# Masked keys filled with the mean of the unmasked ones in a two-layer cross-attention kernel, and masks made by GpSimd

## The diff under test

In the first cross attention the 64 bias matmuls of a block and the bias row go. VectorE instead makes an inverted mask and the count of unmasked keys, multiplies the keys' inverse deviations by the mask, so that masked keys scale to zero, and sums each chunk as it scales it; GpSimd then adds the mean of the unmasked keys at the masked ones (two passes for each of four chunks of 128 x 512), and ScalarE finishes each chunk behind that. A masked key then scores no more than the largest unmasked one, so the maxima stay. The mask of the next block is loaded in the middle of a block. In the second cross attention GpSimd makes the next block's row mask, one query tile at a time, as its last reader is done. The diff, cut to its core (renamed and renumbered semaphores left out):

```diff
...
-    VAR_AFTER, INVERSE_AFTER, SPREAD_AFTER = 8, (9, 10), 11
+    MASK_AFTER, VAR_AFTER, INVERSE_AFTER, SPREAD_AFTER = 3, 8, (9, 10), 11
+    INVERTED = 5
+    NKEYS, KSUMS, KMEANS = m.small[:, 248:249], m.small[:, 250:250 + DC], m.small[:, 254:254 + DC]
...
             load_context(0, m.CTV, values_context)
+            if whole:
+                with sp.If(nb > 1):
+                    wait_alone(sp, inverse_ready, INVERTED + B)
+                    load_mask(1)
...
                 with sp.If(i + 1 < nb):
-                    wait_alone(sp, bias_ready, i + 1 + B)
-                    load_mask(i + 1)
+                    if not whole:
+                        wait_alone(sp, bias_ready, (i + 1) * NQ + B)
+                        load_mask(i + 1)
                     wait_alone(sp, k_projected, i * NK + NK + DC + B)
                     with sp.If(i + 2 < nb):
                         load_context(i + 2, m.CT, context_loaded)
                     keep_values(i, 0)
                     keep_values(i, 1)
+                    if whole:
+                        with sp.If(i + 2 < nb):
+                            wait_alone(sp, inverse_ready, (i + 1) * INVERTED + INVERTED + B)
+                            load_mask(i + 2)
                     for c in range(DC - 1):
                         keep_keys(i + 1, c)
...
                         last = t.matmul(m.pair[(2 * at + half) % 3][:, e, k0:k1], QF[rows(g), c, q * P:(q + 1) * P],
-                                        m.KF[rows(g), c, k0:k1], start=True, stop=not whole)
-                    if not whole:
-                        last.then_inc(scores_ready, 1)
-                if not whole:
-                    return
-                if k == 0:
-                    pe.wait_ge(bias_ready, i + 1 + B)
-                for half in range(2):
-                    for e in range(2):
-                        g = 2 * half + e
-                        last = t.matmul(m.pair[(2 * at + half) % 3][:, e, :], m.PICK[rows(g, 4), :], m.KEYROW[rows(g, 4), :],
-                                        start=False, stop=True)
+                                        m.KF[rows(g), c, k0:k1], start=True, stop=True)
                     last.then_inc(scores_ready, 1)
...
             def finish_keys(j, c, free):
-                act.wait_ge(scores_taken, (B if free is None else spread_pair(free)) + c // 2 + 1)
+                act.wait_ge(keys_filled, j * DC + c + 1 + B)
                 act.wait_ge(keys_stored[c], j * 16 + B)
...
                 query_roots(0)
+                squared_query(2)
                 finish_keys(0, 0, None)
-                finish_keys(0, 1, None)
-                finish_keys(0, 2, None)
-                squared_query(2)
-                finish_keys(0, 3, None)
                 finish_query(0)
                 finish_query(1)
                 squared_query(3)
+                finish_keys(0, 1, None)
                 query_roots(2)
+                finish_keys(0, 2, None)
+                finish_keys(0, 3, None)
                 finish_query(2)
                 finish_query(3)
...
                     values(i, 0)
                     values(i, 1)
                     if norm:
-                        for c in range(DC - 1):
-                            finish_keys(i + 1, c, i)
+                        finish_keys(i + 1, 0, i)
                     values(i, 2)
-                    count_one(3)
+                    if norm:
+                        finish_keys(i + 1, 1, i)
                     values(i, 3)
                     if norm:
-                        finish_keys(i + 1, DC - 1, i)
+                        finish_keys(i + 1, 2, i)
+                        finish_keys(i + 1, 3, i)
+                    count_one(3)
...
         def gpsimd(pool):
             g = nc.gpsimd
+
+            def fill_keys(j):
+
+                wait_alone(pool, mean_ready, j + 1 + B)
+                for c in range(DC):
+                    wait_alone(pool, keys_filled, j * DC + c + B)
+                    g.tensor_scalar(m.FILL, m.MASKED, KMEANS[:, c:c + 1], None, ALU.mult).then_inc(filling, 1)
+                    wait_alone(pool, filling, j * DC + c + 1 + B)
+                    g.tensor_tensor(m.KW[:, c, :], m.KW[:, c, :], m.FILL, ALU.add).then_inc(keys_filled, 1)
+
+            if whole:
+                fill_keys(0)
...
+            def row_bias(j, free, q):
+
+                if q == 0:
+                    pool.wait_ge(mask_loaded, j * 16 + 16 + B)
+                pool.wait_ge(mask_summed, free * NQ + q + 1 + B)
+                wait_alone(pool, scores_taken, first_pair(free) + 2 * (order.index((DC - 1) * NQ + q) + 1))
+                g.tensor_scalar(m.MB[:, q, :], m.MI[:, q, :], 1.0, m.RN[:, q:q + 1], ALU.is_equal, ALU.mult).then_inc(bias_ready, 1)
+
+            if not norm and not begun:
                 for c in range(DC):
-                    pool.wait_ge(k_read, j * NK + c + 1 + B)
-                    pool.wait_ge(keys_stored[c], j * 16 + B)
-                    if free is not None:
-                        pool.wait_ge(scores_ready, chunk_scored(free, c))
-                    pool.sem_inc(UNWAITED[0], 1)
-                    g.tensor_copy(m.KF[:, c, :], m.KW[:, c, :]).then_inc(keys_final, 1)
-
-            if not norm and not begun:
-                copy_keys(0, None)
+                    copy_keys(0, None, c)
             if not norm:
 
                 def body(i):
                     with pool.If(i + 1 < nb):
-                        copy_keys(i + 1, i)
+                        for c in range(DC - 1):
+                            copy_keys(i + 1, i, c)
+                        for q in range(NQ if L.row_mask else 0):
+                            row_bias(i + 1, i, q)
+                        copy_keys(i + 1, i, DC - 1)
+
+                active_loop(pool, nb, body)
+            if whole:
+
+                def body(i):
+                    with pool.If(i + 1 < nb):
+                        fill_keys(i + 1)
...
                 v.reciprocal(s, s).then_inc(inverse_ready, 1)
-
-            def scale(before, at):
+                if part == INVERTED - 2:
+                    dve.wait_ge(bias_ready, j + 1 + B)
+                    dve.wait_ge(inverse_ready, j * INVERTED + INVERTED - 1 + B)
+                    v.tensor_tensor(m.RSTD, m.RSTD, m.KM[:, 0:KB], ALU.mult).then_inc(inverse_ready, 1)
+
+            def scale(j, before, pairs):
 
                 for half in range(2):
-                    dve.wait_ge(scores_ready, before + 2 * at + half + 1)
-                    s = m.KW[:, 2 * half:2 * half + 2, :]
-                    v.tensor_tensor(s, s, m.pair[(2 * at + half) % 3], ALU.mult).then_inc(scores_taken, 1)
-
-            def row_bias(i):
-
-                if not isinstance(i, int):
-                    dve.wait_ge(scores_taken, first_pair(i))
-                    dve.wait_ge(mask_summed, i * NQ + B)
-                dve.wait_ge(mask_loaded, i * 16 + 16 + B)
+                    dve.wait_ge(scores_ready, before + half + 1)
+                    for e in range(2):
+                        c = 2 * half + e
+                        last = v.tensor_tensor_reduce(m.KW[:, c, :], m.KW[:, c, :], pairs[half][:, e, :], 1.0, 0.0,
+                                                      ALU.mult, ALU.add, KSUMS[:, c:c + 1])
+                    last.then_inc(scores_taken, 1)
+                dve.wait_ge(scores_taken, before + 2)
+                v.tensor_scalar(KMEANS, KSUMS, NKEYS, None, ALU.mult).then_inc(mean_ready, 1)
+
+            def first_row_bias():
+
+                dve.wait_ge(mask_loaded, 16 + B)
                 for q in range(NQ):
-                    last = v.tensor_scalar(m.MB[:, q, :], m.MI[:, q, :], 1.0, m.RN[:, q:q + 1], ALU.is_equal, ALU.mult)
-                last.then_inc(bias_ready, 1)
-
-            def key_bias(i):
-
-                if not isinstance(i, int):
-                    dve.wait_ge(scores_taken, first_pair(i))
-                dve.wait_ge(mask_loaded, i * 16 + 16 + B)
-                v.tensor_scalar(m.KEYROW, m.KM[:, 0:KB], m.mask_factor, m.mask_offset, ALU.mult, ALU.add).then_inc(bias_ready, 1)
+                    v.tensor_scalar(m.MB[:, q, :], m.MI[:, q, :], 1.0, m.RN[:, q:q + 1], ALU.is_equal, ALU.mult).then_inc(first_bias, 1)
+
+            def key_mask(j):
+
+                dve.wait_ge(mask_loaded, j * 16 + 16 + B)
+                dve.wait_ge(keys_filled, j * DC + B)
+                v.tensor_scalar(m.MASKED, m.KM[:, 0:KB], -1.0, 1.0, ALU.mult, ALU.add).then_inc(keys_counted, 1)
+                v.tensor_reduce(NKEYS, m.KM[:, 0:KB], AX.X, ALU.add).then_inc(keys_counted, 1)
+                dve.wait_ge(keys_counted, 2 * j + 2 + B)
+                v.reciprocal(NKEYS, NKEYS).then_inc(bias_ready, 1)
...
             def maxima(i, ahead):
-                if L.row_mask:
-                    with dve.If(i >= 1):
-                        row_bias(i)
-                    dve.wait_ge(bias_ready, i + 1 + B)
-                elif dyn:
```

(71 more changed lines are left out.)

3 lines of the change are left out of this document (1 added, 2 removed).

## The computation

```python
# L0_xattn
q = _ln(q, qn_w, qn_b) * scale
k = _ln(k, kn_w, kn_b)
attn = jnp.einsum('bihd,bjhd->bhij', q, k)
attn = jnp.where(padding_mask[:, None, None, :], attn, -jnp.inf)
p = jax.nn.softmax(attn, axis=-1)
...
# L1_xattn
scores = jnp.einsum('bhqd,bhkd->bhqk', Q, K) / jnp.sqrt(jnp.float32(D))
scores = jnp.where(mask == 1, jnp.float32(-1000000000.0), scores)
```

## Where the time went without the edit

| | |
|---|---|
| time, median of 3 runs | 1695.99 us (1682.24 to 1696.46) |
| the profiled execution: time, span | 1691.9 us, 1690.1 us |
| mean granted TensorE clock in it | 0.973 |
| busy in the span: PE, PEld | 1591.2 us (94%), 762.2 us (45%) |
| DVE, ACT, POOL | 1024.2 us (61%), 522.1 us (31%), 103.1 us (6%) |
| L695 score matmuls, all attentions | x1280, 187.1 us, 601 ns each |
| L706 bias matmuls, first cross attention | x256, 376 ns each (median), from 54.7 to 271.8 us |
| L1079 maxima, first cross attention | x128, 150.3 us, 1216 ns each |
| L1086 maxima, second and self attentions | x384, 228.9 us, 656 ns each |

### Profiler output for the unedited kernel

The page is one execution under the profiler, slowest core; times in us unless marked ns, Lnnn a source line. Parts: engine busy times, 40 slices in busy tenths (PEclk is TensorE's granted clock), DMA queues, the critical chain, the costliest instruction groups (busy, mean ns, idle before and its releaser), DMA issues. The chain is left out here.

```text
span 1690.1 us, 28053 instructions
## 1 busy us (share of the span) xinstructions
PE 1591.2 (94%) x9518; PEld 762.2 (45%) x9519; DVE 1024.2 (61%) x1681; ACT 522.1 (31%) x781; POOL 103.1 (6%) x82
## 2 busy tenths in 40 slices
PE   7899998999899889999999899999999899989997
PEld 3333333222243367766675433332222244477775
DVE  5677787999756551111111799998989846652223
ACT  2434434878412410000011111115668512200000
POOL 0200001000001001000001300001100001020002
PEclk9999998999999989999999999998999999979999
DMA  4433332221068957777771432212321020239996
GB/s 169 151 138 126 144 143 83 63 53 37 0 125 123 172 230 283 251 256 241 249 260 34 150 115 74 92 43 95 99 62 50 0 87 33 100 137 333 331 327 226
DMA packets 74460, 240.28 MB, mean 142 GB/s; under 512 B 7600, under 2 KB 21824, under 8 KB 55072
## 3 DMA queue, kind: packets, MB, share of 16 engines
q1 hardware_dynamic: 64752, 220.42, 40.5%
q10 hardware_dynamic: 7088, 10.69, 1.8%
q0 software_dynamic: 2560, 8.39, 1.5%
HBM read 214.04 MB, written 35.91 MB: 148 GB/s over the span
## 5 line engine op out<-in xcount | busy, mean ns | idle before, releaser
L1564 ACT ACTIVATE BIG<-banks 128x1024 f32<-128x1024 f32 (+5 forms) x320 | 282.2, 934 | 121.6 <-PE banks L1510 120.8
L1086 DVE CUSTOM_DVE_ANT_0 BIG<-banks,MASK,MX 128x512 bf16<-128x512 f32 (+5 forms) x384 | 228.9, 656 | 62.8 <-issue 37.5
L2130 PE MATMUL banks<-KF,BIG 128*128 128x160 f32 (+1 forms) x1792 | 229.0, 289 | 1.9 <-DVE KF L1827 1.9
L2130 PEld LDWEIGHTS banks<-KF,BIG 128*128 128x128 f32 x1792 | 226.9, 191 | 8.8 <-issue 8.8
L695 PE MATMUL banks<-KF,XN 32*128 32x512 f32 (+4 forms) x1280 | 187.1, 601 | 13.4 <-DVE MX L1086 4.1
L2100 PE MATMUL banks<-BIG,PB 128*128 128x512 f32 x448 | 198.0, 595 | 0.0
L1503 PE MATMUL banks<-XN,KF 32*128 32x512 f32 (+4 forms) x1280 | 188.1, 614 | 7.5 <-ACT BIG L1564 5.2
L1615 DVE TENSOR_TENSOR PB<-PB,BIG 128x2048 f32<-128x2048 f32 (+5 forms) x78 | 164.7, 2111 | 23.4 <-ACT BIG L1564 21.1
L1079 DVE TENSOR_REDUCE MXW<-banks 128x2 f32<-128x1024 f32 x128 | 150.3, 1216 | 42.1 <-PE banks L706 40.9
L1470 PE MATMUL banks<-BIG,V 128*32 128x512 f32 (+4 forms) x1280 | 160.2, 569 | 4.0 <-ACT BIG L1564 2.4
L2100 PEld LDWEIGHTS banks<-BIG,PB 128*128 128x128 f32 x448 | 82.9, 190 | 100.5 <-issue 100.5
(11 more groups left out here) (294 smaller groups left out, 1455.4 us busy)
## 6 DMA issues: line engine op xcount, KB each, us to landing
BIG<-in_L0f_w SPq DMA_DIRECT2D x64, 1024.0 KB, 4.8
BIG<-in_L1f_w SPq DMA_DIRECT2D x48, 1024.0 KB, 5.3
BIG<-in_mask_q SPq DMA_DIRECT2D x16, 1024.0 KB, 10.3
k_saved<-KF SPq DMA_DIRECT2D x32, 256.0 KB, 2.7
CT<-in_ctx SPq DMA_DIRECT2D x6, 1024.0 KB, 4.8
XNT<-in_ctx SPq DMA_DIRECT2D x6, 1024.0 KB, 6.1
v_saved<-V SPq DMA_DIRECT2D x24, 256.0 KB, 2.4
KF<-k_saved SPq DMA_DIRECT2D x24, 256.0 KB, 3.2
```

The lines of the kernel that those rows point to most:

```text
L1086: last = v.tensor_tensor_reduce(m.JUNK[:, 2 * half + e, k0:k1], pair[:, e, k0:k1], bias, 1.0, mx, ALU.add, ALU.max, mx)
L1564: a.activation(m.PE_[:, s % NP, 2 * half:2 * half + 2, q0:q1], m.pair[(2 * s + half) % 3][:, :, q0:q1], ACT.Exp).then_inc(exp_ready, 1)
L2130: last = t.matmul(out, W1[k][:, d, f * P:(f + 1) * P], XE[:, d, :], start=d == 0, stop=d == DC - 1)
```

## Forecast, written ahead of the run

TensorE was taken to bound the first cross attention's first half; net gains of about 5 us there and 5 to 6 in the second cross attention made 11 us off 1696, so 1685 us, 8 times in 10 between 1668 and 1697.

## On the chip

Change in run time: -1.2%.

| | before | after |
|---|---|---|
| median of 4 runs | 1696.2 us (1682.2 to 1698.3) | 1673.8 us (1666.4 to 1677.8) |
| ratio, with its 95% interval | | 0.9878 (0.9842 to 0.9914) |
| the profiled execution: time, span | 1691.9, 1690.1 us | 1673.2, 1671.4 us |
| mean granted TensorE clock in it | 0.973 | 0.974 |
| POOL busy | 103.1 us (6%) | 170.0 us (10%) |

The groups of the page after that answer to the maxima and the score matmuls (line, engine, operation, tiles, count, then busy us, mean ns and idle time before): L1128 is the old L1086, L711 the old L695, L1119 the old L1079, and the bias matmuls are gone.

The account below looks back on a forecast made before the run.

Parts of the forecast that it names:

- The likeliest case: Whole kernel: a change within 1%, chance 0.65, against 0.29 for faster and 0.06 for slower by over 1%.
- The bias matmuls: First cross attention, three blocks: without them about 39 quads gain 0.22 us each, not 0.32, in all 8.6 us.
- The last block: First cross attention: it already runs at VectorE's pace and gains perhaps 1 us more.
- The bias row at the heads: First cross attention: maxima wait for it at four block heads; its leaving gains about 1 us each, 4 us.
- VectorE's extra work: First cross attention, around inversions and scaling: costs 2 us for each of three blocks and 2 at the start, 8 us.
- The count: First cross attention, VectorE: with its waits it costs half a microsecond net a block.
- The multiplication: First cross attention, VectorE: multiplying by the mask costs another 0.7 us a block.
- The scaling in four pieces: First cross attention, VectorE: costs some 0.7 us more a block, reckoned from 1.21 us for a double piece.
- The 2 us at the start: First cross attention: VectorE's new work costs 2 us at the start, besides 2 us for each of three blocks.
- GpSimd's passes: First cross attention: two a chunk, up to 1.77 us each, about 12 us for four; little of that shows.
- The danger named: Slow GpSimd passes hold ScalarE; TensorE waits 8 us at three heads, 24 against 11 gained, 1709 us; slower: 0.06.
- The row masks: Second cross attention, three block heads: taking VectorE's 1.68 us off, some 2 us with waits, gains 5 to 6 us.

## Review

### Why the prediction was right in the total and wrong in its parts

The forecast was 1685 us, 11 less, in a range of 1668 to 1697; measured were 1673.8 us, 22 less by the medians (ratio 0.9878, 0.9842 to 0.9914). The way and the range held. The likeliest case was said to be a change within 1% and it was 1.2% faster. By the profiled spans 18.7 us went, 15.3 of them in the first half of the first cross attention. The main cause is that the bias matmuls, and TensorE's wait for their row at the head of each block, are gone there: a kernel that differs from before in this alone, and leaves out the key mask's effect on the maxima, had a ratio of 0.9914 (0.9881 to 0.9947), ordinary blocks of 53.45 us instead of 57.32, and a last one of 36.9 instead of 41.8. Taking out the matmuls alone, with the wait for the row kept, gave a ratio of 0.993.

Blocks are compared here without the stretches of a few us in which TensorE's granted clock was at half, 1.2 of 2.4 GHz; they fell at other places in each execution.

Point by point:

- **The bias matmuls, forecast 0.22 us a quad rather than the 0.32 they hold the array.** Right. The quads came every 2.99 us after, 3.20 before, and the same quad without them could be read off the second cross attention in the trace of before. With the matmuls alone taken out, the three ordinary blocks gave 7.4 us (3.2, 2.1 and, taken like the third, 2.1), where 8.6 were forecast, and the last one 2.3 (37.8 us, from about 40.1), 9.7 in all. In that kernel TensorE's wait for the row stood earlier in a block's first quad, and away from the heads the third block gave 2.6 us.
- **The last block, forecast to be at VectorE's pace with 1 us to gain.** Wrong in the gain. The block went from 41.8 to 36.8 us, of which 1.7 us are the clock: in before it was at half for 3.4 us of the block's first quad (4.21 us, the others 2.50). About 3.3 us are the change. The step that failed was to take VectorE's pace as given. Before, VectorE was told of both halves of a quad's scores only behind the bias matmuls; a quad took 2.50 us, its two maxima 2.42, with a gap of 0.17 us every second quad. The array's time was not the limit: a quad that waited for nothing took TensorE 2.12 us without the bias matmuls, so about 2.33 with them, by estimate. With the matmuls gone but VectorE still told of both halves late, the block was 39.4 us, 2.45 a quad; told of each half as it is done, 36.8, 2.28 a quad. So 2.6 of the 3.3 us hang on VectorE being told of the first half early, and 0.7 on all the rest. Why late signals put the maxima 1.24 us apart, and early ones 1.15, the runs don't separate further.
- **The bias row at the heads, forecast 4 us.** About right: with the matmuls gone, making it earlier took a further 1.8 us off an ordinary block, 0.9 off the last and about 0.5 off the first, some 5 us.
- **VectorE's extra work, forecast to cost 8 us.** The largest miss. A kernel with neither bias matmuls, wait for the row nor any of the new work had an ordinary block of 53.45 us, the kernel after 53.9: 0.45 us a block, 1.4 in all. That kernel still makes the bias row behind the inversions, for 0.43 us, so the new work alone cost some 0.9 us a block where 2 were forecast. The count, 1.3 us of work, fell into slack: VectorE idles 0.63 us a quad, and it was made up within two quads. The multiplication cost its 0.7 us, as forecast. The scaling in four pieces, where 0.7 us more were put down, cost 0.15 us net (0.49 in its own quad, 0.34 back in the next). The 2 us at the start were not seen: the first maximum came at 56.0 us, before at 57.2, but the same code of before reached it at 56.1 us in another execution, and that of after at 57.4.
- **GpSimd's passes, forecast as 12 us for four chunks and hidden.** Right: 12.7 us by the trace, and without them the blocks stayed at 53.9 us. The danger named, that late fills hold ScalarE and through it TensorE, is real. With twice the passes each block grew by 9 to 11 us, up to 3.4 of them half clock, and the kernel was slower than before (1.0079, 1.0054 to 1.0104). The Trainium skill, in GPSIMD Engine Reference, section 3.1, has an elementwise add on GpSimd at about twice VectorE's time; the trace agrees with 1.27 us for 128 x 512 of two f32 operands against VectorE's 0.69.
- **The row masks, forecast 5 to 6 us.** Too much: 2.3 us by the profile, 0.7 us at a head, and with that part alone the total did not move (0.9996, 0.9972 to 1.0021). The step that failed was to take VectorE's whole gap at the head for the mask's price. VectorE at a head before, last and first maxima (the mask lies between them):

```profile
1005.15 0.74 DVE L1086 CUSTOM_DVE_ANT_0 BIG<-banks,MASK,MX 128x512 bf16<-128x512 f32 x1
...
1008.19 0.75 DVE L1086 CUSTOM_DVE_ANT_0 BIG<-banks,MASK,MX 128x512 bf16<-128x512 f32 x1 [0.37 <-DVE MASK L1041]
```

and the head after:

```profile
988.79 0.75 DVE L1128 CUSTOM_DVE_ANT_0 BIG<-banks,MASK,MX 128x512 bf16<-128x512 f32 x1
...
989.61 1.14 PE L711 MATMUL banks<-KF,XN 32*128 32x512 f32 x8 [1.11 <-DVE MX L1128]
989.76 2.00 POOL L1030 TENSOR_SCALAR MASK<-MASK,RN 128x512 f32<-128x512 int32 x1 [0.99 <-DVE MX L1128]
...
990.94 0.75 DVE L1128 CUSTOM_DVE_ANT_0 BIG<-banks,MASK,MX 128x512 bf16<-128x512 f32 x1 [1.38 <-PE banks L711]
```

Before, 2.30 us lay between the end of one and the start of the other, after 1.40. TensorE begins a block only when the last maximum has freed its banks (989.61 us), and VectorE then waits 1.38 us for the scores whether or not it has a mask to make. Most of the 1.68 us of mask work ran inside that wait. Of the 0.7 us a head that were gained, 0.47 came with VectorE still making the mask, but signalling each tile by itself, where before it waited 0.37 us for the last tile. Two tries to start TensorE earlier there only moved its wait to a neighbouring bank, and the later blocks stayed within 0.05 us of what they were; so what a mask with nothing to hide behind would cost there stays open.

The terms came to 5 us for the first cross attention and 5.5 for the second; the profiled pair gave 15.3 and 2.3. Without half-clock stretches the four blocks of the first one gained 13.1 us, and the runs price 9.7 (matmuls) + 5.0 (row) - 1.4 (what the new work costs beyond the making of the row) = 13.3. The other 2 us of the 15.3 lie in where the half clock fell and in when the maxima began; no run shows either to come from the change. That the total lay in the range is partly luck: the first cross attention was forecast 8 to 10 us too low and the second 3 too high, and the range reached from 28 us faster to 1 us slower. The medians moved by 22 us and the profiled spans by 18.7; the interval of the ratio, 15 to 27 us, holds both.

### What to carry to other kernels

- To price work taken from a pipelined engine, look for a place in the same trace where the same group runs without it: the period there was right to 0.01 us, the busy time half as much again.
- Work given to an engine that idles a little in every step can cost nothing (1.3 us of counting, into 0.63 us of idle time a quad); work put where that engine is the limit costs its time (0.7 us of multiplication behind the inversions). Before pricing either, decide block by block which engine sets the pace, also in the last block, where the mix is another.
- A small gap that recurs says that two engines wait for each other. Then it matters when each is told that the other is done, not only how long each is busy: here one signal moved forward was worth 2.6 us of a block of 39.4, in a block where TensorE's own work was not the limit. Where the same signal came at an engine that idled anyway, in the ordinary blocks, it was worth nothing.
- Stages of two executions can be compared only with the granted clock of both beside them: here it made 1.7 us of an apparent gain of 5.0 in one block, and hid 1.2 of 3.2 in another.
- Work that runs while its engine would wait for something else anyway is worth less than the gap it fills: subtract what the next operation would wait for without it.

### What the runs showed of the hardware that was not expected

- VectorE's maxima of 128 x 1024 from PSUM, 1.21 us each where they wait for signals, come every 1.15 us when nothing stands between them (9.18 us for eight) and every 1.24 us when two are signalled at once, behind the second half's scores (9.90 us for eight).
- GpSimd is slow on one operand too: the f32 multiplication by a column took 1.57 us for 128 x 512, longer than its addition of two tiles (1.27 us), and the mask from int32 took 2.00 us a tile, where VectorE had made four in 1.68 us.
- The Trainium skill, in TensorEngine Tiling (Array Packing), under Key Properties, says that a change of tiling mode drains TensorE. What the trace shows of such a change, from the full array's key projections to the 32-row scores: four matmuls that come 0.43 us apart (0.53 from the first to the second), and the scores 1.91 us after the first, so 0.2 us more than four times 0.43, in the ordinary quads of before and after alike. What these 0.2 us are made of, no run here separates.
